# A gated recurrence step: one ACT copy with a bias, one product of four parts and one reduction in place of four DVE operations

## What was changed

ACT makes the sums 1 + exp(-x) with a copy whose bias is 1.0, into SBUF. The tiles for (g, e) and (c, n) become the two halves of one tile z, so that i and f multiply all eight columns in one operation, whose result goes to PSUM; one reduction over the pair axis then writes the new (c, n) into z. ACT's write of e waits for the product of the step before, as it did.

```diff
-SUMS, SIGMAS, IG, RN = 480, 488, 496, 504
+SIGMAS, PARTS, RN = 488, 496, 504
...
-            last = pe.matmul(ge[x, at + B:at + 2 * B], c.Weg[:, x], c.ge[:, 0, :], start=False, stop=True, skip_group_check=True)
+            last = pe.matmul(ge[x, at + B:at + 2 * B], c.Weg[:, x], c.z[:, 0, 0, :], start=False, stop=True, skip_group_check=True)
...
-        dve.wait_ge(s.es_ready, k + 1)
-        dve.tensor_scalar(sums, c.es[:, :], 1.0, None, ALU.add).then_inc(s.plus_one, 1)
         dve.wait_ge(s.plus_one, k + 1)
-        dve.reciprocal(sigmas, sums).then_inc(s.gates_ready, 1)
+        dve.reciprocal(sigmas, c.sums[:, :]).then_inc(s.gates_ready, 1)
         dve.wait_ge(s.gates_ready, k + 1)
-        dve.tensor_tensor(c.fcn[:, :, :], c.cn[:, :, :], both(sigmas[:, B:2 * B]), ALU.mult)
         dve.wait_ge(s.ex_ready, k + 1)
-        dve.tensor_tensor(ig, c.ge[:, :, :], both(sigmas[:, 0:B]), ALU.mult).then_inc(s.ig_done, 1)
-        dve.wait_ge(s.ig_done, k + 1)
-        dve.tensor_tensor(c.cn[:, :, :], ig, c.fcn[:, :, :], ALU.add).then_inc(s.c_done, 1)
+        dve.tensor_tensor(parts.rearrange("p (q a b) -> p q a b", a=2, b=B), c.z[:, :, :, :],
+                          sigmas[:, 0:2 * B].rearrange("p (q b) -> p q b", b=B).unsqueeze(2).to_broadcast([P, 2, 2, B]),
+                          ALU.mult).then_inc(s.parts_done, 1)
+        dve.wait_ge(s.parts_done, k + 1)
+        dve.tensor_reduce(c.z[:, 1, :, :].rearrange("p a b -> p (a b)"), parts.rearrange("p (q m) -> p m q", q=2), AX.X, ALU.add).then_inc(s.c_done, 1)
         dve.wait_ge(s.c_done, k + 1)
-        dve.reciprocal(rn, c.cn[:, 1, :])
-        dve.tensor_tensor(c.oc[:, :], c.cn[:, 0, :], sigmas[:, 2 * B:], ALU.mult).then_inc(s.rn_done, 1)
+        dve.reciprocal(rn, c.z[:, 1, 1, :])
+        dve.tensor_tensor(c.oc[:, :], c.z[:, 1, 0, :], sigmas[:, 2 * B:], ALU.mult).then_inc(s.rn_done, 1)
...
         act.activation(c.es[:, :], sb[:, to:to + 3 * B], ACT.Exp, scale=-1.0).then_inc(s.es_ready, 1)
+        act.wait_ge(s.es_ready, k + 1)
+        act.activation(c.sums[:, :], c.es[:, :], ACT.Copy, bias=1.0).then_inc(s.plus_one, 1)
         act.wait_ge(s.e_done, k + 1)
         if k:
-            act.wait_ge(s.ig_done, k)
-        act.activation(c.ge[:, 1, :], ge[:, at + B:at + 2 * B], ACT.Exp).then_inc(s.ex_ready, 1)
+            act.wait_ge(s.parts_done, k)
+        act.activation(c.z[:, 0, 1, :], ge[:, at + B:at + 2 * B], ACT.Exp).then_inc(s.ex_ready, 1)
```

More of the change, by code:

```diff
@@ L476, in __init__ @@
         self.tg_ready, self.es_ready, self.ex_ready = sem("tg_ready"), sem("es_ready"), sem("ex_ready")
-        self.plus_one, self.gates_ready, self.ig_done, self.c_done, self.rn_done, self.h_ready = (
-            sem("plus_one"), sem("gates_ready"), sem("ig_done"), sem("c_done"), sem("rn_done"), sem("h_ready"))
+        self.plus_one, self.gates_ready, self.parts_done, self.c_done, self.rn_done, self.h_ready = (
+            sem("plus_one"), sem("gates_ready"), sem("parts_done"), sem("c_done"), sem("rn_done"), sem("h_ready"))
 GATES = ("g", "i", "f", "o")
-SUMS, SIGMAS, IG, RN = 480, 488, 496, 504
+SIGMAS, PARTS, RN = 488, 496, 504
 def tensor_program(pe, c, s):
@@ L918, in recur @@
         t, i = divmod(k, P)
[L919 to L923, removed]
+        sigmas, rn = d[:, SIGMAS:SIGMAS + 6], d[:, RN:RN + B]
+        parts = d[:, PARTS:PARTS + 4 * B]
         if k == 0:
@@ L1276, in recur_g @@
         act.wait_ge(s.g_done, k + 1)
-        act.activation(c.ge[:, 0, :], ge[:, at:at + B], ACT.Tanh).then_inc(s.tg_ready, 1)
+        act.activation(c.z[:, 0, 0, :], ge[:, at:at + B], ACT.Tanh).then_inc(s.tg_ready, 1)
     def recur(k):
@@ L1717, in pool_program @@
     pool.memset(c.floor[:, 2 * HEADS:], 1e-5).then_inc(s.cleared, 1)
-    pool.memset(c.cn[:, :, :], 0.0).then_inc(s.zeroed, 1)
+    pool.memset(c.z[:, :, :, :], 0.0).then_inc(s.zeroed, 1)
     pool.memset(c.h[1][:, :, :], 0.0).then_inc(s.zeroed, 1)
@@ L1972, in main_phase @@
         c.h = [sb(f"h{i}", [P, B, P]) for i in range(2)]
-        c.ge, c.es, c.oc = sb("ge", [P, 2, B]), sb("es", [P, 3 * B]), sb("oc", [P, B])
-        c.cn, c.fcn = sb("cn", [P, 2, B]), sb("fcn", [P, 2, B])
+        c.z = sb("z", [P, 2, 2, B])
+        c.es, c.sums, c.oc = sb("es", [P, 3 * B]), sb("sums", [P, 3 * B]), sb("oc", [P, B])
         c.bank = ps("banks", [P, 8 * 512])
```

## The program it belongs to

```python
def step(carry, inp):
    h, c, n = carry
    xi_t, xf_t, xg_t, xo_t = inp
    i_t = jax.nn.sigmoid(xi_t + h @ Wih)
    f_t = jax.nn.sigmoid(xf_t + h @ Wfh)
    g_t = jnp.tanh(xg_t + h @ Wgh)
    o_t = jax.nn.sigmoid(xo_t + h @ Woh)
    c_t = f_t * c + i_t * g_t
    n_t = f_t * n + i_t * jnp.exp(g_t @ Weg + beg)
    h_t = o_t * (c_t / n_t)
    return ((h_t, c_t, n_t), h_t)
```

## Baseline

| what | value |
| --- | --- |
| median of 3 runs | 5167.19 us |
| the profiled execution's own time | 5163.14 us |
| its span | 5161.3 us |
| PE busy | 4635.3 us (90%) |
| DVE busy | 4434.7 us (86%) |
| ACT busy | 2938.2 us (57%) |
| POOL busy | 2391.1 us (46%) |
| ACT L1277, 128x2, count and mean of one | 1024, 172 ns |

### Its profile

The page is one execution under the profiler, slowest core; times in us unless marked ns, Lnnn a source line. Parts: engine busy times, 40 slices in busy tenths (PEclk is TensorE's granted clock), DMA queues, the critical chain, the costliest instruction groups (busy, mean ns, idle before and its releaser), DMA issues. The chain is left out here.

```text
span 5161.3 us, 205574 instructions
## 1 busy us (share of the span) xinstructions
PE 4635.3 (90%) x83379; PEld 2823.6 (55%) x83380; DVE 4434.7 (86%) x14688; ACT 2938.2 (57%) x7179; POOL 2391.1 (46%) x2240
## 2 busy tenths in 40 slices
PE   5999999999999999988899999999889999997878
PEld 3555555555555555555555555555555555554454
DVE  5888888899989999999999898999888888885847
ACT  3666666655555565555556555655556666664040
POOL 5666666534434444433344444444336666663000
PEclk7999999999999999999999999999999999998988
DMA  3111011100000000000000000000010000100000
GB/s 128 36 38 37 11 40 45 35 7 30 20 22 17 21 20 18 30 7 23 7 30 21 21 20 18 30 7 30 7 35 22 29 31 20 32 8 11 2 9 12
DMA packets 106829, 127.31 MB, mean 25 GB/s; under 512 B 55014, under 2 KB 87480, under 8 KB 98872
## 3 DMA queue, kind: packets, MB, share of 16 engines
q1 hardware_dynamic: 105788, 114.34, 6.9%
q10 hardware_dynamic: 124, 0.03, 0.0%
HBM read 91.28 MB, written 23.07 MB: 22 GB/s over the span
## 5 line engine op out<-in xcount | busy, mean ns | idle before, releaser
L1640 POOL TENSOR_TENSOR t<-t 128x1024 f32<-128x1024 f32 x192 | 454.2, 2366 | 886.3 <-DVE t L962 886.3
L1647 POOL TENSOR_TENSOR t<-t 128x1024 f32<-128x1024 f32 x192 | 453.5, 2362 | 845.9 <-DVE t L962 845.9
L614 PE MATMUL banks<-Wvo,xq 128*32 128x512 f32 x6144 | 820.4, 602 | 4.1 <-ACT Vw L1354 2.1
L1277 ACT ACTIVATE ge<-banks 128x2 f32<-128x2 f32 x1024 | 176.3, 172 | 809.7 <-PE banks L531 808.6
L1354 ACT COPY Vw<-banks 128x512 f32<-128x512 f32 x768 | 450.0, 586 | 315.0 <-PE banks L614 309.6
L1655 POOL TENSOR_TENSOR t<-t,rnorm 128x1024 f32<-128x1024 f32 x192 | 365.5, 1904 | 411.6 <-DVE rnorm L94 409.3
L957 DVE TENSOR_TENSOR t<-banks,rl 128x1024 f32<-128x1024 f32 x384 | 468.2, 1219 | 73.3 <-ACT sq L1309 46.9
L531 PE MATMUL banks<-h,lent 128*32 128x64 f32 (+7 forms) x8192 | 328.1, 231 | 212.4 <-DVE h L943 206.5
L531 PEld LDWEIGHTS banks<-h,lent 128*32 128x32 f32 x8192 | 171.0, 108 | 616.4 <-DVE h L943 579.7
L1335 ACT COPY KT<-banks 64x512 f32<-64x512 f32 x768 | 445.4, 580 | 42.6 <-PE banks L579 29.7
L962 DVE TENSOR_TENSOR t<-banks,rl 128x1024 f32<-128x1024 f32 x384 | 466.2, 1214 | 0.0
(11 more groups left out here) (345 smaller groups left out, 10064.7 us busy)
## 6 DMA issues: line engine op xcount, KB each, us to landing
Wqk<-in_L_ffn_Wqkv SPq DMA_DIRECT2D x24, 1024.0 KB, 5.1
Wvo<-wvo_kept SPq DMA_DIRECT2D x18, 1024.0 KB, 5.5
rl<-tables SPq DMA_DIRECT2D x24, 512.0 KB, 3.6
W<-in_L_ffn_W SPq DMA_DIRECT2D x24, 341.0 KB
tables<-tables SPq DMA_DIRECT2D x6, 1024.0 KB, 8.4
wvo_kept<-Wvo SPq DMA_DIRECT2D x6, 1024.0 KB, 6.0
v_kept<-Vw SPq DMA_DIRECT2D x24, 256.0 KB, 2.4
Vw<-v_kept SPq DMA_DIRECT2D x24, 256.0 KB, 2.6
```

Source lines behind the costliest of these rows:

```text
L614: last = pe.matmul(vp[WIN * hq:WIN * hq + WIN, :], c.xq[n % 4][:, WIN * w:WIN * w + WIN], c.Wvo[stage % 2][:, hq, :], start=True, stop=True)
L1640: pool.tensor_tensor(t1, t1, t2[:, :], ALU.add).then_inc(s.q_sum, 1)
L1647: pool.tensor_tensor(t1, t1, t2[:, :], ALU.add).then_inc(s.k_sum, 1)
```

## On the chip

The kernel now needs 1.7% less time.

The changed kernel takes 5075.84 us (median of 4 runs, 5073.48 to 5078.27), against 5167.31 us of the kernel before on the same chip. The ratio is 0.9825, with a 95% interval of 0.9808 to 0.9843: 91 us less, or 0.089 us for each of the 1024 steps. The forecast was 5050 us, with a range of 4975 to 5105.

A forecast was written before the change was run, and what follows sets the result against it. DVE was taken to pace the recurrence. Its freed 297 us were held by PE to about 140 us and taken as 117 us, giving 5050 us, with a range of 4975 to 5105 us.

The forecast's parts named there:

- 117: Gain forecast over the recurrence, in us: somewhat less than PE's cap of about 140 us, or 0.11 us a step.
- DVE set the pace before: In the recurrence, DVE sets the pace and hardly ever waits for ACT's exponentials: 8.3 us in 600 us.
- 0.29 us a step come free on DVE, 297 us in all: DVE chain: 0.21 us for the add and 0.08 us for the f product, over 1024 steps, if nothing else steps in.
- PE allows about 140 us at most, since it cannot be denser than outside the recurrence: PE in the recurrence: from 365.7 busy in 400 us to 385.6, the same work takes 379 us, 5.2% less.
- ACT's copy costs about 0.2 us between the gates and the reciprocal where tile work is short: ACT's sums behind its exponential add about 0.2 us; where DVE's tile work is short, only 0.08 us remains as gain.
- Slower, because the copy queues behind ACT's long tile operations: Copy's 0.2 us enters most steps, reduction costs more than the add: 0.05 us a step net, 5218 us; slower outcome's chance 0.04.

## Review

### Why the prediction was right

The measured 5075.8 us lies in the range of 4975 to 5105 us around 5050, and the direction and the mechanism were as forecast: DVE paced the recurrence, the change took time from it, and other bounds took most of that back. The gain was 91 us where 117 were forecast. The size owes something to luck: 117 was an upper limit of PE less a small deduction, while the copy, worth 50 us when removed, had no term in the sum.

**DVE set the pace before.** Right. The forecast read this from DVE's small wait for the gates. In 82% of the steps DVE's tile work outlasted the gates. Cutting half of PE's value product (a matmul of the tile work, 256 of its 512 columns) from the kernel before moved nothing (5164.6 us, ratio 0.9985 to 1.0004): PE only waited longer for h, 227.9 instead of 150.9 us in 2200. PE's lower granted clock in that run hides little: in the steps that it did not touch, a step became 0.011 us shorter.

**0.29 us a step come free on DVE, 297 us in all.** Nearly right. The forecast took 0.21 us for the add and 0.08 us for the separate f product, and nothing extra for the wider product and the reduction. The mean chain from the first small operation to the start of h went from 1.166 to 0.907 us: 0.26 us a step, 265 us in all. The product of eight columns took 171 ns and the reduction 166, where the product of four had taken 160 and the sum 162, so the f product's 0.08 us were worth about 0.06. With the add put back on DVE and the product and reduction kept, the chain was 59 us shorter and not 82.

**PE allows about 140 us at most, since it cannot be denser than outside the recurrence.** That PE would become a bound is borne out; the size of the cap is not shown. Its sum took roughly 2,700 us of recurrence, where 2869.5 were measured; by the same rule the cap is 148 us. With the adding of one left out altogether the kernel came 142 us below the kernel before (5025.9 us), and its recurrence took 2731.3 us instead of 2869.5: 400 us of it had become 381, where the forecast's cap was 379. PE was then busy 2078.8 of 2200 us in the middle of the recurrence, 378 of 400, against 385 outside it. But DVE also still waited 90.3 of 2200 us for ACT in that kernel, so it need not be PE's density that stopped it there. What shows PE as a bound is the cut of half of its value product. The changed kernel lost 65 us by it, 42 of them in the recurrence, and 0.050 us a step in the steps with an undisturbed clock, where the kernel before lost 0.011. So PE's queue became a part of the pace through the change. The Trainium skill, in "Perfetto Trace Analysis", section "Identifying the Most-Contended Engine", warns that the busy share of matmuls is no good measure of how close a kernel is to the roofline, and names the share of peak arithmetic reached and the busy share of weight loads instead. The latter was 60% here (1310.6 of 2200 us), and PE bound all the same, as the cut shows.

**ACT's copy costs about 0.2 us between the gates and the reciprocal where tile work is short.** The mechanism was right, and here lies the term that was mis-sized. The forecast named the copy and gave it no term of its own: it took only 23 us off the cap of 140, and these for heavy PE slots and heavy DVE slots not coinciding. The copy takes 208 ns, and from the exponential's start to DVE's first small operation it is 0.46 us instead of 0.21. It reaches not only the slots with short tile work but also those with one 128x1024 operation, about 1.15 us, since the gates now come 1.28 us after h where they came after 1.02. With the copy and the adding left out, the kernel is 50 us faster than with it: that is the price. With the copy moved alone, 54 us were gained where the chain had become 206 us shorter; with the product and reduction alone, 40 where it had become 59 us shorter.

**The main cause of the measured outcome:** DVE gave up 0.26 us a step, 265 us in all, and 91 us show, because the gates and PE stood close behind DVE. From the kernel before to the changed one, 122 us of the 265 went into DVE's idle time ahead of the gates and 40 into the overlap with its tile work that a waiting step loses. Two things delay the gates, the copy on ACT (50 us when removed) and PE, which is still in its tile work when the earlier h arrives (65 us when its value product is halved, 42 of them in the recurrence). Their reliefs add up: with both, 127 us, and 104 against 46 and 42 in the recurrence alone. DVE's wait for the gates then falls from 0.149 us a step back to 0.041, the level of the kernel before, which was 0.037.

**Slower, because the copy queues behind ACT's long tile operations.** This was the strongest rival, at 5218 us, and it did not come about. In the changed kernel the copy stands directly behind its exponential, 0.22 us start to start, and the wait for the exponential's own operation did not grow (6.9 us in 2200, 7.2 before). The reduction cost 4 ns more than the sum that it replaces. The copy's latency did enter over half of the steps (DVE's tile work outlasted the gates in 45% of them, 82% before), and single kinds of steps became longer, by 0.07 and 0.10 us, where PE was late and the copy came on top.

**What stays open.** Even with both reliefs the recurrence is 196 us shorter than before, and not 265. The account of its steps closes the gap: 19 us stayed in the chain, where the product now waits for e; 30 us are tile work that ends later; 13 us are idle time ahead of the chain, and 7 us lost overlap. The overlap is that DVE starts its next operation about 0.08 us before the last one ends when it need not wait (before: tile work from 2707.67, 1.21 us long, and the add from 2708.80). What makes the tile work end later, a third of it in the steps whose tile work is the Newton steps for the norms, was not tested. How much time the lower clock took from the runs with less PE work was not separated as a whole either; between the kernel before and the same with half of the value product, the steps near a stretch at the lower level became 18 us longer in sum and the others 10 us shorter.

### What to carry to other kernels

When an engine paces a loop, compare for each slot when its own other work ends with when the loop's input arrives. Freeing the engine pays only in slots where the first is later, and only down to the gap between the two; here many had a gap of 0.15 us and 0.26 us were freed. An operation moved to another engine keeps its latency in the loop: ask whether it is dropped from the chain or only relocated. The price of the next bounds is better taken by relieving each one, and by relieving it in the kernel before as a control.

### What the runs showed of the hardware

The copy with a bias on 6 columns from SBUF took 208 ns on ACT, the exponential of 6 columns from PSUM 179 ns, and DVE's add of the same 6 columns 160 ns: moving it made it slower. The groups by line of the changed kernel between 1200 and 3400 us:

```profile
L1284 ACT ACTIVATE sums<-es 128x6 f32<-128x6 f32 x817 | 170.2, 208 | 25.9
L1282 ACT ACTIVATE es<-banks 128x6 f32<-128x6 f32 x817 | 145.9, 179 | 71.8 <-PE banks L537 6.9
```

The Trainium skill says in "VectorE: DVE Perf Modes", section "The TRN2 errata — SBUF-src ops pay a fixed extra latency per instruction", that ACT pays a larger fixed cost for a source in SBUF than for one in PSUM, 224 against 172 cycles at 1.2 GHz. That difference is an estimated 43 ns from that page; the trace shows 29 ns between these two, which also differ in function, so it agrees in direction.

With less work on PE, its granted clock was lower. Between 600 and 1000 us, nearly all of it ahead of the first step, the changed kernel had 1.00, the upper level of 2.4 GHz throughout; the same kernel with half of the value product had a mean of 0.94, so part of that stretch was spent at the lower level of 1.2 GHz. PE had been busy 381.15 and 365.62 us in it. The kernel before gave the same pair, 1.00 and 0.94. So a run that takes PE work away can show less than its full effect: up to the first step the cut kernel was 4.5 us later, not earlier. Windows (as above), first the changed kernel, then with the cut:

```profile
600.00:1000.00 400.00, 381.15 (x4855) 221.51 (x4851) 343.78 (x609) 270.71 (x464) 253.95 (x234) 1.00 0.11 34
```
```profile
600.00:1000.00 400.00, 365.62 (x4777) 234.22 (x4776) 342.75 (x598) 265.67 (x457) 254.49 (x235) 0.94 0.11 34
```

Small DVE operations in the Newton steps (which find the inverse roots of the norms) sometimes last far longer than the rest of their kind, and which one it is moves from kernel to kernel. The first operation (L101, 128x40) averaged 441 ns before and 236 ns after between 1200 and 3400 us, the second (L85) 241 and 420 ns. Their sum hardly changed, 682 and 656 ns. The timelines show what the long ones have in common. In the two kernels and this window, 69 of the 306 records of these two operations took over 300 ns, up to 1095 ns. Every one of them began while a POOL instruction was running, most often the scaling of the probabilities (L1672 before, L1670 after), and ended 38 to 58 ns after that instruction had ended. The others mostly took about 200 and 185 ns, and only 3 of them began under a POOL instruction that outlasted them. So these operations seem to stand until POOL is done; no run here took POOL's work away to show it, and what the two engines share is not shown.
